# Gathers four experts ahead, position tables made a layer earlier, and the decoder's mask added by VectorE

## What was changed

In l0f each expert has a gather buffer of its own, in the space of the normalised rows and their transposes, which are no longer read by then; four experts are gathered at first and expert e + 4 after the scatter of expert e. The one-hot rows are compared eight at a time, half of the rank products start after the first choice, and one product moves from GpSimd to VectorE. The position tables are made during l1f, on ScalarE and GpSimd, with the factor as exp(-log(1 + ...)) on ScalarE and no reciprocal; l2a only reads them. In the decoder the mask is spread over all partitions once, as 0 or 1e30; the scale is negated, so that the scores come out negated; VectorE adds the mask to the scores, writes the sum to SBUF and takes its minimum in one instruction per half bank; ScalarE reads that sum with scale -1. The mask products are gone, a bank of scores is free once VectorE has read it, and the output of pair k - 3 comes at the end of an iteration. (The code of a routing form that no block uses is dropped as well.)

```diff
 # dispatched (l0f)
-        xg = [sb(f"xg{i}", [P, PER, D]) for i in range(XG)]
+        xg = [xn[:, e, :, :] for e in range(NC)] + [xnT[:, e, :].rearrange("p (t d) -> p t d", d=D) for e in range(E - NC)]
...
             def gather(e):
-                if e >= XG:
-                    pool.wait_ge(xgT_psum, e - XG + 1)
                 for j in range(PER):
-                    pool.indirect_dma_start(xg[e % XG][:, j, :], None, g.rows_in[:, :],
+                    pool.indirect_dma_start(xg[e][:, j, :], None, g.rows_in[:, :],
...
-            for e in range(XG):
+            for e in range(4):
                 gather(e)
...
                 scatter(e)
-                if e + XG < E:
-                    gather(e + XG)
+                if e + 4 < E:
+                    gather(e + 4)
...
-            for k in range(NK):
-                dve.tensor_scalar(low_hot[:, k, :], row_iota[:, :], low[:, k:k + 1], None, ALU.is_equal).then_inc(hot, 1)
+            for k in range(0, NK, HOT):
+                dve.tensor_tensor(low_hot[:, k:k + HOT, :], row_iota[:, :].unsqueeze(1).to_broadcast([P, HOT, P]),
+                                  low[:, k:k + HOT].unsqueeze(2).to_broadcast([P, HOT, P]), ALU.is_equal).then_inc(hot, 1)
 # attention (l2a)
-                if alibi:
-                    distances()
-                    position_biases()
                 for h in range(H):
                     maximum(0, 0, h)
-                    if alibi:
-                        factor(h)
 # experts (l1f), ScalarE; GpSimd makes the distances before, and subtracts afterwards
+            def position_logs(heads):
+                for hd in heads:
+                    act.activation(g.al[:, hd, :], logd[0][:, :], ACT.Ln, bias=1.0, scale=decay[:, 2, hd:hd + 1]).then_inc(al_log, 1)
+
+            def position_factors():
+                for hd in range(H):
+                    act.activation(g.alw[:, hd, :], logd[1][:, :], ACT.Ln, bias=1.0, scale=decay[:, 2, hd:hd + 1]).then_inc(alw_log, 1)
+                act.wait_ge(alw_log, H)
+                act.activation(g.alw[:, :, :], g.alw[:, :, :], ACT.Exp, scale=-1.0).then_inc(alw_made, 1)
+
+            if decay_raw is not None:
+                decays()
+                position_logs(range(4))
             for c in range(NC):
                 act.wait_ge(xnT_psum.sem, xnT_psum.at(c))
                 act.activation(xnT[:, c, :], t_banks[c][:, :], ACT.Copy).then_inc(xnT_done.sem, 1)
+            if decay_raw is not None:
+                position_logs(range(4, H))
             act.wait_ge(rdy, 1)
...
             m.then_inc(ra, 1)
+            if decay_raw is not None:
+                position_factors()
 # decoder (l2x), VectorE
-                    dve.tensor_reduce(negm[:, k % 2, j, :], s1[bank(h)][:, :].rearrange("p (t c) -> p t c", t=TPB), AX.X, ALU.max,
-                                      negate=True).then_inc(max_done.sem, 1)
+                    dve.sem_inc(g.spare, 1)
+                    for t in range(TPB):
+
+                        m = dve.tensor_tensor_reduce(out=prob[:, k % 4, j, t, :], in0=s1[bank(h)][:, t * S:(t + 1) * S], in1=mb[:, i, :], scale=1.0,
+                                                     scalar=3e38, op0=ALU.add, op1=ALU.min, accum_out=negm[:, k % 2, j, t:t + 1])
+                    m.then_inc(max_done.sem, 1)
 # decoder, ScalarE
-                    m = act.activation(prob[:, k % 4, j, t, :], s1[bank(h)][:, t * S:(t + 1) * S], ACT.Exp, bias=negm[:, k % 2, j, t:t + 1],
+                    m = act.activation(prob[:, k % 4, j, t, :], prob[:, k % 4, j, t, :], ACT.Exp, bias=negm[:, k % 2, j, t:t + 1], scale=-1.0,
 # decoder, TensorE
-                    pe.wait_ge(exp_done.sem, exp_done.at(p, before(2 * k + j) + 1))
+                    pe.wait_ge(max_done.sem, max_done.at(p, before(2 * k + j) + 1))
...
-                    pe.matmul(banks[j][:, :].rearrange("p (t n) -> p t n", t=TPB), neg[rows, :],
-                              mb[rows, i, :].unsqueeze(1).to_broadcast([WD, TPB, S]), start=True, stop=False, tile_position=(j * WD, 0))
...
-                    if prev or k > 2:
-                        weighted(p, k - 3)
...
+                    if prev or k > 2:
+                        weighted(p, k - 3)
```

More of the change, by code:

```diff
@@ L176, in attention @@
         if alibi:
[L178 to L185, removed]
+            al, alw = g.al, g.alw
         s1 = [ps(f"s1_{i}", [P, 512]) for i in range(2)]
@@ L393, in first @@
                 values(1, 1)
-                if alibi:
-                    pool.wait_ge(setup_a, 5)
-                    for h in range(H):
-                        pool.tensor_scalar(alw[:, h, :], logd[:, 1, :], decay[:, 1, h:h + 1], 1.0, ALU.mult, ALU.add).then_inc(setup_p, 1)
                 if full_mask is not None:
@@ L433, in _ @@
                 dve.tensor_scalar(kmb[:, :], kmi[:, :], 0.0, NEG, ALU.is_equal, ALU.mult).then_inc(setup_v, 1)
[L435 to L457, removed]
             def layer_norm(b):
@@ L634, in _ @@
             start(act, [xnT_done, exp_done, u_done, onT_done])
[L635 to L653, removed]
             def transposed(b):
@@ L928, in experts @@
         acc_done = count("acc_done", TPC * E)
[L929 to L934, removed]
         if routing == "choice":
@@ L941, in experts @@
             bm = sb("bm", [NE, NT, D])
+        if decay_raw is not None:
+            dist, logd = [g.cosq, g.cosk], [g.sinq, g.sink]
+            dmask = sb("dmask", [P, S])
+            decay = sb("decay", [P, 3, H])
+            dist_made, decay_act, decay_made, al_log, alw_log, alw_made, al_made = (
+                sem(n) for n in ("dist_made", "decay_act", "decay_made", "al_log", "alw_log", "alw_made", "al_made"))
         block = ctx.enter_context(nc.Block())
@@ L958, in _ @@
         def _(pool):
[L959 to L963, removed]
+            if decay_raw is not None:
+                pool.iota(dist[0][:, :], pattern=[[-1, S]], base=P, channel_multiplier=1,
+                          allow_small_or_imprecise_dtypes=True).then_inc(dist_made, 1)
+                pool.iota(dist[1][:, :], pattern=[[1, S]], base=0, channel_multiplier=-1,
+                          allow_small_or_imprecise_dtypes=True).then_inc(dist_made, 1)
+                pool.wait_ge(dist_made, 2)
+                pool.tensor_scalar(dmask[:, :], dist[0][:, :], 0.0, NEG, ALU.is_lt, ALU.mult).then_inc(dist_made, 1)
+                pool.wait_ge(dist_made, 3)
+                for k in range(2):
+                    pool.tensor_scalar(dist[k][:, :], dist[k][:, :], 0.0, None, ALU.max).then_inc(dist_made, 1)
+                pool.wait_ge(g.loaded["l2a"], 16 * g.n_loads["l2a"])
+                pool.tensor_scalar(decay[:, 1, :], decay_raw[:, :], 0.0, None, ALU.max).then_inc(decay_made, 1)
+                pool.wait_ge(decay_act, 3)
+                pool.wait_ge(decay_made, 1)
+                pool.tensor_tensor(decay[:, 2, :], decay[:, 1, :], decay[:, 0, :], ALU.add).then_inc(decay_made, 1)
             pool.wait_ge(ln, NC + NT + 1)
@@ L967, in _ @@
                 pool.tensor_tensor(rstd[:, tiles], var_eps[:, tiles], g.half[:, 0:TPC], ALU.pow).then_inc(rstd_done, 1)
+            if decay_raw is not None:
+                for hd in range(H):
+                    pool.wait_ge(al_log, hd + 1)
+                    pool.tensor_tensor(g.al[:, hd, :], dmask[:, :], g.al[:, hd, :], ALU.subtract).then_inc(al_made, 1)
+                pool.wait_ge(al_made, H)
         @block.vector
@@ L1120, in _, with decays @@
             act.wait_ge(g.loaded[name], 16 * g.n_loads[name])
+            def decays():
+                act.wait_ge(g.loaded["l2a"], 16 * g.n_loads["l2a"])
+                act.activation(decay[:, 0, :], decay_raw[:, :], ACT.Abs).then_inc(decay_act, 1)
+                act.wait_ge(decay_act, 1)
+                act.activation(decay[:, 0, :], decay[:, 0, :], ACT.Exp, scale=-1.0).then_inc(decay_act, 1)
+                act.wait_ge(decay_act, 2)
+                act.activation(decay[:, 0, :], decay[:, 0, :], ACT.Ln, bias=1.0).then_inc(decay_act, 1)
+                act.wait_ge(dist_made, 5)
+                for k in range(2):
+                    act.activation(logd[k][:, :], dist[k][:, :], ACT.Ln, bias=1.0).then_inc(decay_act, 1)
+                act.wait_ge(decay_act, 5)
+                act.wait_ge(decay_made, 2)
+            def position_logs(heads):
+                for hd in heads:
+                    act.activation(g.al[:, hd, :], logd[0][:, :], ACT.Ln, bias=1.0, scale=decay[:, 2, hd:hd + 1]).then_inc(al_log, 1)
+            def position_factors():
+                for hd in range(H):
+                    act.activation(g.alw[:, hd, :], logd[1][:, :], ACT.Ln, bias=1.0, scale=decay[:, 2, hd:hd + 1]).then_inc(alw_log, 1)
+                act.wait_ge(alw_log, H)
+                act.activation(g.alw[:, :, :], g.alw[:, :, :], ACT.Exp, scale=-1.0).then_inc(alw_made, 1)
+            if decay_raw is not None:
+                decays()
+                position_logs(range(4))
```

(81 more changed lines are left out.)

55 lines of the change are left out of this document (11 added, 44 removed).

## The program it belongs to

```python
# first expert layer (layer 0): 8 experts, 2 per token, at most CAPACITY rows each
y[token] += weight * (gelu(x[token] @ w_gate[e]) @ w_down[e])

# layer 2 attention, 16 heads of 8
decay = softplus(decay_raw)                                  # one number per head
logw = -log1p(decay[:, None, None] * log1p(max(i - j, 0)))   # 16 x 256 x 256
att = softmax(q @ k.T / sqrt(8) + causal + logw)

# layer 2 decoder: self attention, then cross attention, 16 heads of 64, then a feed-forward
sim = q @ k.T * 64 ** -0.5
sim = where(mask[:, None, None, :], -finfo.max, sim)         # the same keys are hidden from every query
att = softmax(sim)
```

## The kernel as it stood

| what | value |
|---|---|
| median of three runs | 2905.69 us (2897.7 to 2908.6) |
| the profiled execution | 2902.39 us, span 2900.7 us |
| busy share of the span | TensorE 80%, VectorE 59%, ScalarE 38%, GpSimd 20% |
| mean granted TensorE clock | 0.891 of full speed |
| indirect gathers of l0f | issued from 356.2 to 467.3 us, 2.5 us from issue to landing |
| l0f cadence | transposes of successive experts at 377.59, 394.84, 414.34, 432.40, 451.65 and 469.81 us |
| l2a opening, VectorE | position terms from 1180.73 to 1190.28 us, then 16 maxima with a reciprocal of 1.74 us after each |
| decoder scores | 1448.8 to 2135.0 us |

### Its profile

How to read it: one execution, slowest core, us unless ns; L and a number is a source line. 1 busy time by engine, 2 the same in 40 slices (tenths; PEclk the granted TensorE clock), 3 DMA queues, 4 the chain that set the end, 5 groups by cost and what they waited for, 6 DMA issues and landing times. The chain is left out here.

```text
span 2900.7 us, 53145 instructions
## 1 busy us (share of the span) xinstructions
PE 2310.0 (80%) x17981; PEld 1630.3 (56%) x17981; DVE 1697.6 (59%) x5550; ACT 1108.5 (38%) x2699; POOL 575.8 (20%) x723
## 2 busy tenths in 40 slices
PE   5758454678689699277699999999977688699898
PEld 3537333466366466155466666666655466366565
DVE  3437501666575544877466766676654676576344
ACT  3425210134255122133365656556532244244322
POOL 2122243100000000255622222222210000222000
PEclk8669677799799799599899999999997799799899
DMA  5010111421231000222000000000001131332000
GB/s 199 0 32 1 44 30 55 131 62 49 60 88 44 1 0 7 52 59 58 21 1 3 3 2 5 1 3 3 1 28 42 48 84 46 85 94 70 1 0 15
DMA packets 74694, 110.85 MB, mean 38 GB/s; under 512 B 11335, under 2 KB 54919, under 8 KB 72969
## 3 DMA queue, kind: packets, MB, share of 16 engines
q1 hardware_dynamic: 72430, 103.90, 13.1%
q0 software_dynamic: 2048, 4.20, 0.5%
HBM read 87.93 MB, written 22.18 MB: 38 GB/s over the span
## 5 line engine op out<-in xcount | busy, mean ns | idle before, releaser
L2659 ACT ACTIVATE l2x_prob<-l2x_s,l2x_negm 128x256 f32<-128x256 f32 x512 | 239.3, 478 | 253.5 <-DVE l2x_negm L2563 253.4
L2563 DVE TENSOR_REDUCE l2x_negm<-l2x_s 128x2 f32<-128x512 f32 x256 | 164.3, 684 | 188.7 <-PE l2x_s L2778 188.7
L2439 POOL TENSOR_TENSOR l2x_prob<-l2x_prob,l2x_rz 128x512 f32<-128x512 f32 x128 | 133.8, 1045 | 409.2 <-DVE l2x_rz L2557 409.2
L2574 DVE TENSOR_SCALAR l2x_probT<-l2x_pt 128x512 f32<-128x512 f32 x256 | 164.1, 682 | 1.4 <-PE l2x_pt L2791 1.3
L2802 PE MATMUL l2x_ob<-l2x_probT,l2x_va 128*64 128x256 f32 x1024 | 138.8, 392 | 0.0
L2791 PE MATMUL l2x_pt<-ident,l2x_prob 128*128 128x128 f32 x1024 | 132.9, 273 | 1.3 <-DVE l2x_probT L2574 1.2
L2778 PE MATMUL l2x_s<-l2x_qk 64*128 64x256 f32 x1024 | 132.4, 378 | 0.0
L2791 PEld LDWEIGHTS l2x_pt<-ident,l2x_prob 128*128 128x128 f32 x1024 | 119.6, 141 | 16.0 <-issue 3.5
L1172 PE MATMUL l1f_ub<-l1f_xnT,area_b 128*128 (+1 forms) x256 | 118.9, 608 | 1.4 <-DVE l1f_h L1096 1.4
L1172 PE MATMUL l3f_ub<-l3f_xnT,area_a 128*128 (+1 forms) x256 | 118.3, 606 | 0.7 <-DVE l3f_h L1096 0.7
L681 ACT ACTIVATE l3x_prob<-l3x_s 128x512 f32<-128x512 f32 x128 | 76.4, 597 | 99.5 <-PE l3x_s L734 98.5
(11 more groups left out here) (741 smaller groups left out, 6257.3 us busy)
## 6 DMA issues: line engine op xcount, KB each, us to landing
stack<-qk_parts SPq DMA_DIRECT2D x80, 288.0 KB
stack<-qk_parts SPq DMA_DIRECT2D x240, 96.0 KB
stack<-in_zeros SPq DMA_DIRECT2D x4, 896.0 KB
qk_parts<-l1a_parts SPq DMA_DIRECT2D x48, 64.0 KB, 2.0
qk_parts<-l1x_parts SPq DMA_DIRECT2D x48, 64.0 KB, 2.0
qk_parts<-l2a_parts SPq DMA_DIRECT2D x48, 64.0 KB, 2.0
area_a<-in_L_ffn_W SPq DMA_DIRECT2D x3, 1024.0 KB, 7.0
qk_parts<-l3a_parts SPq DMA_DIRECT2D x48, 64.0 KB, 2.0
```

The costliest lines, as they stand in the source:

```text
L2439: pool.tensor_tensor(prob[:, k % 4, 1, :, :], prob[:, k % 4, 1, :, :], rz[:, k % 2, 1, :].unsqueeze(2).to_broadcast([P, TPB, S]), ALU.mult ...
L2563: dve.tensor_reduce(negm[:, k % 2, j, :], s1[bank(h)][:, :].rearrange("p (t c) -> p t c", t=TPB), AX.X, ALU.max, negate=True).then_inc(max ...
L2574: dve.tensor_scalar(probT[:, k % 2, j, :, :].rearrange("p t n -> p (t n)"), pt[j][:, :], 1.0, None, ALU.mult).then_inc(pt_done.sem, 1)
L2659: m = act.activation(prob[:, k % 4, j, t, :], s1[bank(h)][:, t * S:(t + 1) * S], ACT.Exp, bias=negm[:, k % 2, j, t:t + 1], accum_out=rowsu ...
```

## On the chip

Run time went down by 3.6%.

The changed kernel takes 2798.14 us (median of 4 runs, 2792.26 to 2806.09), against 2903.74 us for the kernel before, measured beside it (4 runs, 2897.7 to 2908.6). The ratio is 0.9639, 95% interval 0.9605 to 0.9673. That is the forecast number almost to the microsecond, but one of its large terms was wrong by 37 us, and others made up for it.

What follows compares the result with a forecast made beforehand. Each changed block had its own bound: TensorE in the decoder, gather waits in the first expert layer, VectorE in the layer 2 attention opening. 42 + 38 + 31 - 3 = 108 us saved, so 2798 us, range 2770 to 2832.

Steps and rivals of the forecast that it cites:

- First expert layer, 38 us forecast: First expert layer: gathering a whole expert earlier ends five of seven TensorE waits, cadence falling from 18.8 us to 10-11, saving 38 us.
- Layer 2 attention, 31 us forecast: Opening of layer 2 attention: 9.6 us of terms and 27.9 us of reciprocals leave VectorE's path, counted as 31 us saved.
- The loss forecast for the new place: Logarithms move under the long choice of tokens; the few ahead of it and the table loads cost about 3 us.
- Decoder, 42 us forecast: Decoder: mask products holding 50.1 us of TensorE's time go; VectorE late in layer-norm iterations, so 42 us counted as saved.
- 82 us of VectorE's time: Decoder: per head, 1006 ns of VectorE operations and accumulator reads replace a 684 ns reduction, 82 us more over 256 heads.
- The warning that the time could end slower: Decoder: VectorE becomes the limit, no TensorE time returns, all 82 us land: about 2922 us; slower by over 0.5%: 0.02.

## Afterwards

### Why the number was right and one step of it was not

The main cause of the gain of 105.6 us is the first expert layer, where each expert's rows are now gathered an expert earlier: the block went from 189.4 to 139.7 us, and with the eight buffers kept but three experts ahead as before it took 187.4 us, the whole kernel 2848.93 instead of 2798.14 us. The second is the position tables, which left VectorE's path in the opening of the layer 2 attention: 32.5 us in the block, 36.0 us with that part alone. The decoder, on which the forecast counted for most, gave 4.7 us.

- **First expert layer, 38 us forecast, 49.7 measured.** The mechanism was right: TensorE waited up to 9.6 us per expert for a gather that GpSimd could only issue after the scatter of an earlier expert, and with one expert more ahead these waits shrank from 46.2 to 8.1 us. The size was too small. An expert was taken as 10 to 11 us; it became 9.6 us on average (47.8 us for five, where it was 92.2), because the expert gathered ahead at the start follows after 7.4 us and the others at GpSimd's own 10.2 us. TensorE's own work, which the forecast took as those 10 to 11 us, was 9.2 us per expert before and is 7.9 us now: the same 221 products went from 46.0 to 39.7 us as the mean granted clock rose from 0.79 to 0.96, since TensorE no longer stands idle for 9 us ahead of each expert. With three experts ahead again the clock was back at 0.75. As GpSimd sets the pace now, this clock is worth about 2 us by estimate (the first interval would be 9.2 us and not 7.4). The last 5 us lie ahead of and behind the five intervals; the changed routing lets the first gather go out 2.9 us sooner in the block (32.5 us into it instead of 35.4).
- **Layer 2 attention, 31 us forecast, 32.5 measured.** 9.6 us of position terms and 27.9 us of reciprocals stood on VectorE ahead of the first exponentials with next to no idle time before them (1.4 us). The first exponential comes 68.7 us into the block before and 34.2 us after. The loss forecast for the new place was 3 us; the block ahead grew by 0.6 us in these two traces, and by 2.8 us if all traces with and without the tables there are averaged. The long part costs nothing, since ScalarE is done 9.28 us before it is needed.
- **Decoder, 42 us forecast, 4.7 measured: this is the step that failed.** The forecast said that the mask products hold 50.1 us of TensorE's time, of which 42 would come back, with VectorE late only in the iterations with a layer norm. The 50.1 us is the busy time of a group whose products are shown as 0.39 us long. From start to start a pair of products held TensorE for 0.23 us, and without them the score products take 0.12 us longer to get going. With the mask products left out and nothing put in their place the decoder fell by 13.6 us only; in the old order of the loop no more was to be had. What replaces them costs 16.3 us: with it, and the old order of the loop, the decoder took 736.4 us, 2.7 more than before. The forecast priced the replacement at 82 us of VectorE's time, which TensorE would hide but for 8 us. VectorE's maxima hold it for 187.5 us in place of 164.3, so 23 us more and not 82, because operations overlap. But the exponentials, which read SBUF now, hold ScalarE 16 us longer too (270.1 to 285.8 us), and between them ScalarE makes the copies that TensorE waits for: TensorE's idle time that ScalarE ends rose from 4.7 to 14.5 us. Which share of the 16.3 us is VectorE's and which ScalarE's was not tried and stays open. The new place of the output of pair k - 3, at the end of an iteration, to which the forecast gave nothing, returned 7.7 us: 13.6 - 16.3 + 7.7 = 5.0 us. Each of the three is a difference between single traces, good to about 2 us.
- **Why the sum came out all the same.** In the traces the blocks changed by -96.2 us against a forecast of -108. The decoder fell 37 us short; the first expert layer gave 12 more, the layer 2 attention and the block ahead 4 more, and 12.5 us came from two blocks whose code had not changed, less 2.6 us in the other six. The last 9 us between 96 and 105.6 are mostly that the profiled execution of the changed kernel was the slowest of its four. The hit on 2798 us is luck: the misses happened to cancel, and the 12.5 us are no work of the change as far as is known. The range of 2770 to 2832 us is what the argument was worth.
- **The warning that the time could end slower** needed 82 us of VectorE on the path and none of TensorE's time back. VectorE was held 23 us longer, and the whole replacement cost the block 16.3 us.

### What to carry to other kernels

Before pricing work that is to go or to come, take it from start to start, and not from lengths. For VectorE the busy time of the group, which counts overlaps once, was good enough: operations with 82 us of added lengths held the engine for 23 us more. For TensorE it was not: the mask's group showed 50.1 us of busy time and was worth 13.6 us. One run that leaves the suspect out and puts nothing in its place bounds the gain before anything is built to replace it. When one queue issues both the gathers and the scatters of a pipeline, ask after whose output a gather can be issued at all; one step more of distance was worth 48 us, and after it the queue's own rate (eight issues of 1.27 us per expert) is the limit. And where TensorE's waits go, its clock can rise: work that took 46.0 us in the trace before took 39.7 us in the one after.

### What was not expected of the hardware

- Blocks whose code is the same differ by 5 to 10 us between programs. l3a took 204.7 and 203.8 us in two of the traces (the kernel before and the one without the mask) and 194.4 to 196.7 us in the other five. VectorE in order of time in the kernel before, at the start of the second round of l3a's loop (115 us into the block), and then at the same place of the changed kernel:

```profile
2388.11 0.28 DVE L563 TENSOR_SCALAR l3a_mT<-l3a_pa 32x256 bf16<-32x256 bf16 x1 [0.94 <-PE l3a_pa L753]
2396.79 0.49 DVE L462 BATCH_NORM_STATS2 l3a_stats<-x 128x6 f32 x2 [8.39 <-issue]
```

```profile
2298.99 0.28 DVE L515 TENSOR_SCALAR l3a_mT<-l3a_pa 32x256 bf16<-32x256 bf16 x1 [1.20 <-PE l3a_pa L678]
2299.55 0.49 DVE L416 BATCH_NORM_STATS2 l3a_stats<-x 128x6 f32 x2 [0.28 <-issue]
```

  8.39 us pass in which VectorE waits for nothing that the profile shows, 8.1 us in the run without the mask, and about 0.3 us in the other five. The Trainium skill, page "Runtime: NRT & Kernel Launch", section on instruction fetch mechanics, says that a taken branch whose target is outside the instructions held forces a fetch ahead of the next one. The place fits, as the branch back stands between the two rows, but the same branch costs 0.3 us in five of the traces, and no run here moved the code on purpose, so the cause stays open.
- An exponential of 256 columns shows 478 ns when it reads PSUM and 499 ns when it reads SBUF (512 of each, before and after; the rows of L2659 and L2626).
- In l0f the mean granted TensorE clock rose from 0.73 (350 to 510 us before) to 0.81 (350 to 460 us after), with TensorE busy for 66 of 110 us instead of 79 of 160. With three experts ahead, and the waits back, it was 0.72 (350 to 508 us).
